# Splitting a product into fp16 halves: the low half by VectorE in SBUF, or by TensorE in PSUM

**Profile.** How to read it: one execution, slowest core, us unless ns; L and a number is a source line. 1 busy time by engine, 2 the same in 40 slices (tenths; PEclk the granted TensorE clock), 3 DMA queues, 4 the chain that set the end, 5 groups by cost and what they waited for, 6 DMA issues and landing times. The chain is left out here.

```text
span 2950.5 us, 64390 instructions; the slowest of 8 cores (2938.2 to 2950.5 us)
## 1 busy us (share of the span) xinstructions
PE 2500.4 (85%) x24984; PEld 1884.9 (64%) x24984; DVE 2548.1 (86%) x7345; ACT 1351.9 (46%) x2362; POOL 229.6 (8%) x198
## 2 busy tenths in 40 slices
PE   3489999999999989976888886699999998968996
PEld 3278888888888878863455554488888894432223
DVE  7899999999999999848999946999999966667984
ACT  4444544444444444434555433244444542024772
POOL 3200000000000000000434231000000000001000
PEclk7699999999999999988899776799999998987998
DMA  8211000000000000010000006000000000012101
GB/s 214 88 38 56 7 5 5 5 5 5 5 5 5 5 6 4 2 51 0 1 1 1 1 1 187 1 5 6 5 5 5 4 2 30 1 60 54 42 22 41
DMA packets 63679, 72.95 MB, mean 25 GB/s; under 512 B 30928, under 2 KB 55568, under 8 KB 61968
## 3 DMA queue, kind: packets, MB, share of 16 engines
q1 hardware_dynamic: 63376, 68.84, 8.0%
HBM read 49.64 MB, written 19.19 MB: 23 GB/s over the span
## 5 line engine op out<-in xcount | busy, mean ns | idle before, releaser
L601 PE MATMUL peer0b_psX<-peer_keyout,peer0b_GP 128*128 128x256 f16 x3072 | 396.6, 281 | 70.3 <-DVE peer0b_GP L739 70.3
L584 PE MATMUL peer0b_psO<-peer_yTp,peer_keyin 128*128 128x128 f16 x6144 | 386.9, 220 | 0.0
L584 PEld LDWEIGHTS peer0b_psO<-peer_yTp,peer_keyin 128*128 128x128 f16 x6144 | 366.9, 98 | 19.9 <-issue 3.8
L601 PEld LDWEIGHTS peer0b_psX<-peer_keyout,peer0b_GP 128*128 128x128 f16 x3072 | 297.4, 102 | 112.1 <-DVE peer0b_GP L739 75.9
L687 ACT ACTIVATE peer0b_G<-peer0b_psO 128x512 f32<-128x512 f32 x256 | 154.1, 602 | 444.6 <-PE peer0b_psO L584 444.3
L615 PE MATMUL peer0b_psA<-peer0b_right,peer0b_left 128*128 128x64 f16 x4096 | 295.3, 241 | 31.6 <-DVE peer0b_right L761 31.1
L615 PEld LDWEIGHTS peer0b_psA<-peer0b_right,peer0b_left 128*128 128x128 f16 x4096 | 261.1, 117 | 38.7 <-DVE peer0b_right L761 37.8
L601 PE MATMUL peer1b_psX<-peer_keyout,peer1b_GP 128*128 128x256 f16 x1536 | 198.4, 281 | 30.3 <-DVE peer1b_GP L739 30.3
L673 ACT ACTIVATE peer0b_GP<-peer0b_G 128x512 f16<-128x512 f32 x256 | 159.9, 624 | 133.6 <-DVE peer0b_G L732 133.3
L732 DVE TENSOR_TENSOR peer0b_G<-peer0b_G,peer0b_A 128x512 f32<-128x512 f32 x256 | 175.2, 684 | 25.3 <-ACT peer0b_G L687 25.2
L584 PE MATMUL peer1b_psO<-peer_yTp,peer_keyin 128*128 128x128 f16 x3072 | 195.6, 221 | 0.0
(11 more groups left out here) (449 smaller groups left out, 4783.5 us busy)
## 6 DMA issues: line engine op xcount, KB each, us to landing
peer_yTp<-yT_scratch SPq DMA_DIRECT2D x48, 128.0 KB, 2.0
all_x<-in_x SPq DMA_DIRECT2D x4, 1024.0 KB, 12.5
peer0a_raw<-in_key_inT SPq DMA_DIRECT2D x16, 256.0 KB, 3.7
yT_scratch<-peer0a_yTh SPq DMA_DIRECT2D x16, 256.0 KB, 4.4
peer0b_G<-in_key_out SPq DMA_DIRECT2D x16, 256.0 KB, 3.2
keys_scratch<-peer_keyin SPq DMA_DIRECT2D x2, 2048.0 KB, 8.2
keys_scratch<-peer_keyout SPq DMA_DIRECT2D x2, 2048.0 KB, 7.6
peer_keyin<-keys_scratch SPq DMA_DIRECT2D x2, 2048.0 KB, 14.1
```

Source lines behind the costliest of these rows:

```text
L584: mm = pe.matmul(psO[:, g % 2, j * P:(j + 1) * P], keyin[:, kp, at:at + P], yTp[:, t % RT, yp, h, :], start=(h == 0 and n == 0), stop=(h = ...
L601: mm = pe.matmul(psX[:, k, 0:D], GP[:, g % RING, gp, j * P:(j + 1) * P], keyout[:, kp, jj * D:(jj + 1) * D], start=(jj == 0 and n == 0), s ...
```

**Timings so far.**

- time, median of 3 runs: 2960.57 us (2959.63 to 3036.92)
- the profiled execution's own time: 2952.28 us
- its span, slowest core: 2950.5 us
- span of all cores: 2938.2 to 2950.5 us
- TensorE busy: 2500.4 us, 85%
- VectorE busy: 2548.1 us, 86%
- ScalarE busy: 1351.9 us, 46%
- mean granted TensorE clock, slowest core: 0.906

**Task.**

```python
def _L0_ffn_ref(inputs, gamma, beta, w_q, keys, key_in, key_out):
    ...
    scores, pk = jax.lax.top_k(all_scores, k)
    idx = jnp.take_along_axis(all_idx, pk, axis=-1)
    w_down = key_in[idx]
    w_up = key_out[idx]
    o = jnp.einsum('bnd,bnhkd->bnhk', inputs, w_down)
    o = jax.nn.gelu(o, approximate=False) * jax.nn.softmax(scores, axis=-1)
    return jnp.einsum('bnhk,bnhkd->bnd', o, w_up)
...
x = x + 0.5 * _L0_ffn_ref(_layernorm(x, axis=-1), ...)
x = x + _L0_attn_ref(_layernorm(x, axis=-1), ...)
x = x + 0.5 * _L0_ffn_ref(_layernorm(x, axis=-1), ...)
```

**Change tried.** The product is written by VectorE into the PSUM bank that held the products of the group, not back to SBUF. ScalarE reads it out as fp16 (high). TensorE then multiplies the high half by a negated identity and accumulates into the same bank, which leaves the low half there, and ScalarE reads that out too. The subtraction on VectorE is gone. A bank is now held until the low half is out, so there are three instead of two; for that the output accumulator psX has one bank instead of two. TensorE's first combine of a tile therefore waits for the addition of the tile before, and that addition (add_x) moves from group 4 to group 3 of VectorE.

```diff
--- before.py
+++ after.py
@@ -484,10 +484,12 @@
             A = b.sb("A", [P, 2, NJ, P])
             G = b.sb("G", [P, RING, JG * P])
             GP = b.sb("GP", [P, RING, 2, JG * P], F16)
-            psO = b.ps("psO", [P, 2, 512])
+            neg_ident = b.sb("neg_ident", [P, P], F16)
+            BANKS = 3
+            psO = b.ps("psO", [P, BANKS, 512])
             psA = b.ps("psA", [P, 2, 512])
             psS = b.ps("psS", [P, 512])
-            psX = b.ps("psX", [P, 2, 512])
+            psX = b.ps("psX", [P, 512])
             psI = b.ps("psI", [P, 1024], F16)
 
             sims_done, sim_copied, sim_used = (
@@ -497,7 +499,8 @@
             factors_ready, built, A_ready = b.sem("factors_ready"), b.sem("built"), b.sem("A_ready")
             o_done, gelu_done, prod_ready, prod_used, x_added = (
                 b.sem(n) for n in ("o_done", "gelu_done", "prod_ready", "prod_used", "x_added"))
-            high_ready, parts_ready = b.sem("high_ready"), b.sem("parts_ready")
+            high_ready, rest_ready, parts_ready = b.sem("high_ready"), b.sem("rest_ready"), b.sem("parts_ready")
+            neg_ready = b.sem("neg_ready")
             consts = b.sem("consts")
 
             out_in = [b.sem(f"out_in{k}") for k in range(RING)]
@@ -519,6 +522,12 @@
 
             def has(t):
                 return 0 <= t < NT
+
+            def bank(t, g):
+                return psO[:, (NG * t + g) % BANKS, :]
+
+            def before(t, g, back):
+                return divmod(NG * t + g - back, NG)
 
             with nc.Block() as block:
                 @block.gpsimd
@@ -576,17 +585,25 @@
 
                             pe.wait_ge(keys_there, 16 * len(KEYS))
 
-                        wait_count(pe, gelu_done, NG * t + g - 1)
+                        wait_count(pe, parts_ready, NG * t + g + 1 - BANKS)
                         for j in range(JG):
                             for h in range(DH):
                                 at = h * NE + (g * JG + j) * P
                                 for n, (kp, yp) in enumerate(PASSES):
-                                    mm = pe.matmul(psO[:, g % 2, j * P:(j + 1) * P], keyin[:, kp, at:at + P],
-                                                   yTp[:, t % RT, yp, h, :], start=(h == 0 and n == 0),
-                                                   stop=(h == DH - 1 and n == 2))
+                                    mm = pe.matmul(bank(t, g)[:, j * P:(j + 1) * P], keyin[:, kp, at:at + P],
+                                                   yTp[:, t % RT, yp, h, :], start=(j == 0 and h == 0 and n == 0),
+                                                   stop=False, skip_group_check=True)
                         mm.then_inc(o_done, 1)
 
-                    def combine(t, g, k):
+                    def subtract(t, g):
+
+                        if t == 0 and g == 0:
+                            pe.wait_ge(neg_ready, 1)
+                        pe.wait_ge(high_ready, NG * t + g + 1)
+                        pe.matmul(bank(t, g), neg_ident[:], GP[:, g % RING, 0, :], start=False, stop=True,
+                                  skip_group_check=True).then_inc(rest_ready, 1)
+
+                    def combine(t, g):
 
                         pe.wait_ge(parts_ready, NG * t + g + 1)
                         if t == 0 and g == 0 and SPLIT_KEYS:
@@ -594,11 +611,11 @@
                             pe.wait_ge(out_low, PIECES)
                         if g == 0:
 
-                            wait_count(pe, x_added, t - 1)
+                            wait_count(pe, x_added, t)
                         for j in range(JG):
                             jj = g * JG + j
                             for n, (gp, kp) in enumerate(PASSES):
-                                mm = pe.matmul(psX[:, k, 0:D], GP[:, g % RING, gp, j * P:(j + 1) * P],
+                                mm = pe.matmul(psX[:, 0:D], GP[:, g % RING, gp, j * P:(j + 1) * P],
                                                keyout[:, kp, jj * D:(jj + 1) * D],
                                                start=(jj == 0 and n == 0), stop=(jj == NJ - 1 and n == 2))
                         mm.then_inc(prod_used, 1)
@@ -647,14 +664,17 @@
                             if has(t + 1):
                                 build(t + 1, g)
                             if g >= LAG and has(t):
-                                combine(t, g - LAG, k)
+                                combine(t, g - LAG)
                             if g < LAG and has(t - 1):
-                                combine(t - 1, NG - LAG + g, 1 - k)
+                                combine(t - 1, NG - LAG + g)
                             if g in (3, 5) and has(t + LEAD):
                                 similarities(t + LEAD, g // 5)
+                            if has(before(t, g, 1)[0]):
+                                subtract(*before(t, g, 1))
                     run(pe, step)
+                    subtract(NT - 1, NG - 1)
                     for g in range(NG - LAG, NG):
-                        combine(NT - 1, g, 1)
+                        combine(NT - 1, g)
 
                 @block.scalar
                 def _(act):
@@ -670,26 +690,31 @@
 
                         act.wait_ge(prod_ready, NG * t + g + 1)
                         wait_count(act, prod_used, NG * t + g - RING + 1)
-                        act.activation(GP[:, g % RING, 0, :], G[:, g % RING, :], ACT.Copy).then_inc(high_ready, 1)
+                        act.activation(GP[:, g % RING, 0, :], bank(t, g), ACT.Copy).then_inc(high_ready, 1)
+
+                    def low(t, g):
+
+                        act.wait_ge(rest_ready, NG * t + g + 1)
+                        act.activation(GP[:, g % RING, 1, :], bank(t, g), ACT.Copy).then_inc(parts_ready, 1)
 
                     def step(t, i, k=None):
                         k = t % 2 if k is None else k
                         u = t + LEAD
                         for g in range(NG):
                             split_high(t, g)
+                            if has(before(t, g, 2)[0]):
+                                low(*before(t, g, 2))
                             if t == 0 and g == 0 and SPLIT_KEYS:
 
                                 act.wait_ge(out_low, PIECES)
                             if has(t):
 
                                 act.wait_ge(o_done, NG * t + g + 1)
-                                wait_count(act, parts_ready, NG * t + g - RING + 1)
-                                act.activation(G[:, g % RING, :], psO[:, g % 2, :], ACT.Gelu, scale=1 / KS
+                                wait_count(act, prod_ready, NG * t + g - RING + 1)
+                                act.activation(G[:, g % RING, :], bank(t, g), ACT.Gelu, scale=1 / KS
                                                ).then_inc(gelu_done, 1)
-                            if g > 0 and has(t):
-                                high(t, g - 1)
-                            if g == 0 and has(t - 1):
-                                high(t - 1, NG - 1)
+                            if has(before(t, g, 1)[0]):
+                                high(*before(t, g, 1))
                             if g == 2 and has(t + 2):
                                 v = t + 2
 
@@ -719,6 +744,8 @@
                                 act.activation(sim[:, half * 512:(half + 1) * 512], psS[:], ACT.Copy).then_inc(sim_copied, 1)
                     run(act, step)
                     high(NT - 1, NG - 1)
+                    low(NT - 1, NG - 2)
+                    low(NT - 1, NG - 1)
 
                 @block.vector
                 def _(dve):
@@ -729,15 +756,9 @@
                         dve.wait_ge(gelu_done, NG * t + g + 1)
                         if g == 0:
                             dve.wait_ge(A_ready, NG * t + NG)
-                        dve.tensor_tensor(G[:, g % RING, :], G[:, g % RING, :],
+                        dve.tensor_tensor(bank(t, g), G[:, g % RING, :],
                                           A[:, k, g * JG:(g + 1) * JG, :].rearrange("p j n -> p (j n)"),
                                           ALU.mult).then_inc(prod_ready, 1)
-
-                    def low(t, g):
-
-                        dve.wait_ge(high_ready, NG * t + g + 1)
-                        dve.tensor_tensor(GP[:, g % RING, 1, :], G[:, g % RING, :], GP[:, g % RING, 0, :], ALU.subtract
-                                          ).then_inc(parts_ready, 1)
 
                     def factors(u, h, stage, k):
 
@@ -835,11 +856,11 @@
                             dve.tensor_tensor(cat[:, 4, :, :], twice(wt[:]), cat[:, 3, :, :], ALU.subtract
                                               ).then_inc(cat_ready, 1)
 
-                    def add_x(t, k):
+                    def add_x(t):
 
                         dve.wait_ge(prod_used, NG * t + NG)
                         xt = tile_of(x, t)
-                        dve.scalar_tensor_tensor(out=xt, in0=psX[:, k, 0:D], scalar=0.5 / (PS * KS), in1=xt,
```

(15 more changed lines are left out.)

**Forecast.** VectorE and TensorE both near their limit, the tile's front setting the period: 16.5 + 21.3 + 0.8 = 38.6 against about 37.0 us, on 48 tiles +75 us (+20 without the lowered clock); predicted 3025 us, range 2960 to 3065.

**Outcome.** The kernel now needs 1.3% more time.

| | before | after |
|---|---|---|
| median | 2961.39 us (4 runs, 2959.63 to 3036.92) | 2997.82 us (4 runs, 2993.92 to 3000.23) |
| ratio to before | | 1.013, 95% interval 1.0115 to 1.0146 |
| profiled span, slowest core | 2950.5 us | 2994.0 us |
| VectorE busy, whole span | 2548.1 us | 2339.9 us |
| TensorE busy, whole span | 2500.4 us | 2566.3 us |

Medians here are over all executions of a kernel; ratios and their 95% intervals leave out those in which one die or both ran slower at a lower clock.

A forecast was written before the change was run, and what follows sets the result against it.

The forecast's parts named there:

- The front of the tile: From TensorE's tile start to group 0's combine: 16.5 us against 16.8, as the wait for add_x replaces the low subtraction's.
- The part behind it: From a tile's first combine on: the old 20.2 us plus 1.1 us for five subtract matmuls.
- a wait at group 6: TensorE's subtract of group 6 waits for ScalarE's high copy, behind a late gelu and one more low copy: about 0.8 us.
- The clock: After TensorE's wait at the first combine: +75 us in all; if about 2.1 us no longer lowers it, +20 us.
- What the low clock cost the kernel before: Group 0's combine behind a 2.38 us stall in the old tile: 2.74 instead of 1.49 us, a lowered clock.
- The tile taken as the measure: Old tile used for comparison: about 37.0 us, against 38.6 forecast, 1.6 us more on 48 tiles.
- The way to the other side: add_x comes before TensorE asks, both stalls vanish: a tile takes TensorE's own 34.5 to 35.5 us, some 2890 us.
- The late gelu of group 7: ScalarE's gelu at 624.52, late by two table loads; TensorE's matmuls of it were done near 623.2.
- slower by over 2%: Outcome for the whole kernel, against its time before; chance 0.54.
- the one it gave 0.38: Outcome for the whole kernel: within 2% of its time before; chance 0.38.

**Why the prediction was right: the saving turned into a wait, and the clock took less than forecast.**

The main cause of the measured loss of 1.3% (2961.4 to 2997.8 us) is the wait of TensorE's first combine of each tile for the addition to x. The single output accumulator makes this combine depend on that addition, and VectorE reaches the addition only at the head of its group 3. The wait is 2.1 us per tile, and behind it the clock falls to half in every third tile. With that addition made one group earlier, and all else of the change kept, the kernel took 2888.1 us, 0.971 of the time before, and a tile fell from 37.6 to 34.8 us. With the low half merely taken off VectorE in the old kernel (the subtraction left out of the computation) it took 2799.7 us, a tile 32.8 us. So the steps are: tile before 36.8 us; the relief brings it to 32.8; the added matmuls, with the wait at the last group, bring it to 34.8; the new wait and its clock to 37.6. About 160 us were won, 90 were paid for the work moved, and 110 were lost to the wait.

Point by point:

- **The front of the tile stays as long as it was.** The forecast said that VectorE's shorter groups would not help, since its addition to x at the head of group 3 takes the place of the low subtraction as what the first combine waits for: 16.5 us after the tile's start against 16.8, with a wait of about 2.1 us. Measured: 16.48 us and 2.12 us. The same holds for the whole: VectorE idles 72.6 of 525 us waiting for gelu, in a loop that ran no faster.
- **The part behind it grows by five matmuls and a wait at group 6.** Forecast 1.1 and 0.8 us. The first holds: the matmul behind a subtract starts 0.22 us after it. (The forecast's own division, 1.49 us by six, gives 0.25; the 0.22 is right all the same.) The wait made up 0.6 us, as the subtract came 1.95 us after the start of the combine ahead of it (605.27 and 603.32), and in most other groups 1.33. With ScalarE's copy of the similarities moved out of the way a tile without a fall of the clock took 36.6 instead of 37.1 us. The term was 0.2 us too large.
- **The clock is the term that was mis-sized.** The forecast gave +75 us if the shorter wait still lowered the clock in each tile, +20 if in none, and put the likeliest nearer the first. It fell in 9 of 27 tiles of core 0 (9 to 11 on the eight cores). A tile takes 37.1 us without a fall and 38.45 with one, 37.6 on average: nearer the second, +36 us instead of +64. The Trainium skill, page "TensorE: Matmul & The Clock Gate", Part 1, says that a gate passes only part of the clock's pulses, set by how busy the array has lately been, and that the monitor runs free of the program, so that one kernel can meet it in different phases. The traces fit this: the same 2.12 us wait was followed by a combine of 1.47 us in one tile and of 2.72 us in the one before it. Why the fall comes in every third tile is not shown by a run.
- **What the low clock cost the kernel before was read wrongly.** The forecast took the 2.74 us of the tile that it read, instead of 1.49, as part of the old tile's length. But there the combine behind the wait was slowed in 19 of 29 tiles of core 0, in most of these only in part, and the tile was 36.73 us long with a combine of 1.48 us and with one of 2.74. VectorE, with 0.2 us of waits in 525, set that length, and TensorE had slack behind its wait. In the changed kernel TensorE has none there, and a fall costs 1.35 us.
- **The tile taken as the measure was a long one.** The forecast set 38.6 against about 37.0 us; that was the distance between two starts of TensorE, in a tile with a full fall of the clock. The mean before was 36.78, so this errs the other way, by 0.2 us per tile. The forecast also counted 48 full tiles. The two loops have 38 whose length is that of a full tile, which gives some 31 us of the 40 by which they grew; the rest arose at their ends.
- **The way to the other side was described rightly and did not happen.** If the addition came in time, a tile would take 34.5 to 35.5 us and the kernel some 2890. With the addition one group earlier it took 34.8 and 2888.1.
- **The late gelu of group 7.** It comes behind two table loads, as the forecast said, each 1.28 us long. The Trainium skill, page "ScalarE: Activation LUTs", section "What ACT_TABLE_LOAD costs", gives 1283 ns for a load, as here, and some 1380 ns more for a drain. The second is not seen here, and the measurement decides: in the changed kernel the load starts at 602.84, right behind a copy that ends at 602.82, and the gelu follows at 604.13.

So the mechanism and its 2.1 us were forecast and came. The size is in part luck: the ten full tiles counted too many (8 us at 0.8 each) about make up for the ends of the loops, which the forecast left out, and the 0.2 us of the base for those of the wait. The outcome that the forecast held likeliest, slower by over 2%, did not come; the measured 1.3% lies in the one it gave 0.38.

TensorE's added matmuls are not the main cause of the loss. With them left out, and the wait for the addition kept, the kernel still took 2986.8 us. The five behind the wait were saved, but the wait grew from 2.12 to 3.38 us in most tiles, as TensorE now started a tile sooner than VectorE was ready for it, and the clock then fell in each tile. They do cost something once the wait is gone, the 2.0 us between 32.8 and 34.8 us: the eight matmuls 1.8 us by 0.22 each, the wait at group 6 0.6 us, less the 0.4 us that TensorE's weight loads wait per tile for a one-hot factor when only the relief is made, and which is absent with the whole change. That split is worked out, not measured by a run of its own.

**What to carry to other kernels.**

When work is taken off the engine that seems to be the limit, ask for each wait of a period what will end last in its place, in the same units (us after the start of the tile). A buffer given up to pay for the change is the first place to look: its release sits somewhere in the relieved engine's order, and moving that one instruction a group earlier was here worth 110 us, three times what the whole change cost. Where a wait of this kind stands, work saved on the waiting engine may buy nothing. It did not in two runs: 0.5 us less behind the wait and 1.5 us less (the added matmuls left out) left the mean tile at 37.6 us, since the clock fell in 17 and in 27 of 27 tiles instead of 9, and in the second the wait grew as well. And the lowered clock cost time only where TensorE had no slack behind its wait: nothing in the kernel before, 1.35 us per fall in the changed one.

**What the hardware did that I had not expected.**

- A wait of the same length can cost different amounts. With 2.12 us of idle time the granted clock fell in 9 of 27 tiles, and in 17 of 27 where the tile was 0.5 us shorter; with 3.4 to 3.7 us it fell in all 27; with waits of no more than 0.5 us it stayed at 1.00 over 525 us. In the changed kernel and these variants a fall made the tile 1.3 to 1.7 us longer, which can outweigh a saving of 0.5 us. In the kernel before, with waits of 2.4 us, the combine was slowed in 19 of 29 tiles, and these tiles were no longer than the others.
- VectorE's product written to PSUM took 695 ns, against 684 to SBUF in the kernel before; ScalarE's copy to fp16 took 589 ns from PSUM, against 624 from SBUF in the page before. Moving the product to PSUM cost VectorE 11 ns per group.
